# Window attention with group norm: the output projection in three fp32r passes instead of one fp32 matmul

**Profiler page.** How to read it: one execution, slowest core, us unless ns; L and a number is a source line. 1 busy time by engine, 2 the same in 40 slices (tenths; PEclk the granted TensorE clock), 3 DMA queues, 4 the chain that set the end, 5 groups by cost and what they waited for, 6 DMA issues and landing times. The chain is left out here.

```text
span 658.7 us, 41713 instructions; the slowest of 8 cores (651.7 to 658.7 us)
## 1 busy us (share of the span) xinstructions
PE 586.1 (89%) x19086; PEld 504.9 (77%) x19086; DVE 529.9 (80%) x463; ACT 458.5 (70%) x642; POOL 540.1 (82%) x276
## 2 busy tenths in 40 slices
PE   0964088999999999999999999999999999999985
PEld 0653057888888888888888888888888888888863
DVE  1977856788888888888888888888888888888872
ACT  0000016888888888888888888888888888888861
POOL 8002003999999999999999999999999999999982
PEclk9976588999999999999999999999999999999996
DMA  8999900010222222222222222211111111111112
GB/s 246 329 328 327 336 19 1 0 49 35 91 89 86 91 98 98 98 99 98 98 98 98 98 98 98 98 49 49 49 49 49 49 49 49 49 49 49 49 51 100
DMA packets 12557, 64.87 MB, mean 98 GB/s; under 512 B 1392, under 2 KB 2288, under 8 KB 12528
## 3 DMA queue, kind: packets, MB, share of 16 engines
q1 hardware_dynamic: 12528, 64.56, 28.1%
HBM read 38.86 MB, written 25.69 MB: 98 GB/s over the span
## 5 line engine op out<-in xcount | busy, mean ns | idle before, releaser
L293 POOL TENSOR_TENSOR att<-expd,rden 128x1568 f32<-128x1568 f32 x64 | 226.4, 3538 | 0.0
L646 DVE TENSOR_REDUCE smax<-ps_scores 128x392 f32<-128x1568 f32 x64 | 114.7, 1792 | 70.2 <-PE ps_scores L477 70.2
L662 DVE RECIPROCAL rden<-den 128x392 f32<-128x392 f32 x64 | 166.0, 2594 | 3.1 <-POOL den L286 2.9
L259 POOL TENSOR_TENSOR xn_low<-pixels,xn_high 128x784 fp32r<-128x784 f32 x64 | 119.8, 1872 | 41.8 <-ACT xn_high L313 41.8
L279 POOL TENSOR_TENSOR half<-expd 128x784 f32<-128x784 f32 x64 | 119.6, 1869 | 19.9 <-ACT expd L379 14.2
L477 PE MATMUL ps_scores<-queries,keys 32*64 32x49 f32 x8448 | 103.0, 231 | 21.3 <-issue 9.0
L477 PEld LDWEIGHTS ps_scores<-queries,keys 32*64 32x64 f32 x8448 | 96.3, 132 | 29.4 <-issue 29.4
L498 PE MATMUL ps_out<-att_out,w_proj 128*128 128x392 f32 x278 | 116.6, 505 | 2.0 <-PEq L502 2.0
L653 DVE TENSOR_TENSOR expd<-smax,ps_scores 128x1568 f32<-128x1568 f32 x64 | 114.4, 1787 | 2.2
L490 PEld LDWEIGHTS ps_out<-att,values 49*32 49x32 f32 x8448 | 82.8, 106 | 26.6 <-issue 26.6
L490 PE MATMUL ps_out<-att,values 49*32 49x49 f32 x8448 | 91.9, 214 | 7.7 <-issue 4.0
(11 more groups left out here) (64 smaller groups left out, 780.0 us busy)
## 6 DMA issues: line engine op xcount, KB each, us to landing
pixels<-x SPq DMA_DIRECT2D x47, 784.0 KB, 19.0
out<-pixels SPq DMA_DIRECT2D x31, 784.0 KB, 4.0
pixels<-x SPq DMA_DIRECT2D x4, 196.0 KB, 21.6
out<-pixels SPq DMA_DIRECT2D x2, 392.0 KB, 2.6
w_qkv<-w_qkv_t SPq DMA_DIRECT2D x1, 192.0 KB, 8.2
w_proj<-w_proj_t SPq DMA_DIRECT2D x1, 64.0 KB, 8.2
group<-group_mean SPq DMA_DIRECT2D x1, 64.0 KB, 8.6
```

The source lines that it names most:

```text
L259: pool.tensor_tensor(xn_low[:, u % RING, :], unit_pixels(u), plain(xn_high[:, u % RING, :]), ALU.subtract).then_inc(s_low, 1)
L293: pool.tensor_tensor(att[:, u % RING, :, :], expd[:, u % EXPS, :, :], rden[:, u % 2, :].unsqueeze(1).broadcast_to([P, NH, PN]), ALU.mult). ...
L646: dve.tensor_reduce(smax[:, :], ps_s[:, :, 0:PN].rearrange("p h n -> p n h"), AX.X, ALU.max).then_inc(s_max, 1)
L662: dve.reciprocal(rden[:, u % 2, :], den[:, u % 2, :]).then_inc(s_r, 1)
```

**Starting point.**

| | before |
|---|---|
| median of 3 runs | 659.64 us (658.64 to 729.04) |
| profiled execution | 660.58 us, span of its slowest core 658.7 us |
| busy, share of the span | PE 586.1 us (89%), POOL 540.1 (82%), DVE 529.9 (80%), ACT 458.5 (70%) |
| busy in the 100 us from 300 to 400 us | PE 98.31, POOL 97.43, DVE 85.62, ACT 84.27 us |
| granted TensorE clock, 134 to 600 us | 1.00 |
| fp32r passes in sequence (q and k) | start 0.17 to 0.18 us apart |
| DVE subtraction of the maximum, 128x1568 | 1787 ns |
| DVE residual add, 128x392 | 567 ns, two per unit |
| DVE idle, 200 to 600 us | 46.3 us in 47 waits for the scores, longest 1.0 us |

**Computes.**

```python
x = x + _L0_conv_ref(_gn(x), w_qkv, w_proj)      # x: 8 x 128 x 224 x 224, fp32

# _gn: group norm, 32 groups of 4 channels, over a whole image
# _L0_conv_ref: attention in windows of 7 x 7, 4 heads of 32 channels
qkv = jnp.einsum('bcxy,oc->boxy', xw, w_qkv).reshape(Bwin, 3 * C, N)   # N = 49
...
scores = jnp.einsum('bnhd,bmhd->bnmh', q, k) * scale
attn = jax.nn.softmax(scores, axis=-1)
out = jnp.einsum('bnmh,bmhd->bnhd', attn, v)
...
out = jnp.einsum('bchw,oc->bohw', out, w_proj)
```

**Patch.** The projection reads a high and a low part (both fp32r) of the weights and of the attended values, and adds up high x high, low weights x high, high weights x low. ScalarE makes the high part with the copy that it made before, now ahead of the next unit's high part of the pixels. VectorE makes the low part, PSUM minus high part, between the reciprocal and the maximum, and it now signals `s_o`. The weights are split once at the start. GpSimd clears one tile more of 128x1568.

```diff
+            pool.wait_ge(s_ph, 1)
+            pool.tensor_tensor(w_proj_low[:, :], w_proj[:, :], plain(w_proj_high[:, :]),
+                               ALU.subtract).then_inc(s_pl, 1)
...
+            act.wait_ge(s_w, 48)
+            act.activation(w_proj_high[:, :], w_proj[:, :], ACT.Copy).then_inc(s_ph, 1)
...
                 act.wait_ge(s_p[1], LEAD_P[1] + u - 1)
-                act.activation(att_out[:, u % 2, :, :, :].rearrange("p a j n -> p j a n"),
+                act.activation(att_high[:, u % 2, :, :, :].rearrange("p a j n -> p j a n"),
                                ps_o[:, :, 0:PN].rearrange("p j (a n) -> p j a n", n=N),
-                               ACT.Copy).then_inc(s_o, 1)
+                               ACT.Copy).then_inc(s_oh, 1)
...
-                   (normalise, -2), (next_high_part, 2), (copy_attended, -4), (exp, -1),
+                   (normalise, -2), (copy_attended, -4), (next_high_part, 2), (exp, -1),
...
             def project(u, o):
-                tokens = att_out[:, u % RING, :, :, :].rearrange("p a j n -> p (a j n)")
-                pe.matmul(ps_o[:, o, 0:TOK], w_proj[:, :], tokens[:, o * TOK:(o + 1) * TOK],
-                          start=True, stop=True).then_inc(s_p[o], 1)
+                def tokens(part):
+                    flat = part[:, u % RING, :, :, :].rearrange("p a j n -> p (a j n)")
+                    return flat[:, o * TOK:(o + 1) * TOK]
+
+                pe.matmul(ps_o[:, o, 0:TOK], w_proj_high[:, :], tokens(att_high), start=True, stop=False)
+                pe.matmul(ps_o[:, o, 0:TOK], w_proj_low[:, :], tokens(att_high), start=False, stop=False)
+                pe.matmul(ps_o[:, o, 0:TOK], w_proj_high[:, :], tokens(att_low), start=False,
+                          stop=True).then_inc(s_p[o], 1)
...
+            def low_of_attended(u):
+                dve.wait_ge(s_oh, u + 1)
+                dve.wait_ge(s_p[1], LEAD_P[1] + u - 1)
+                dve.tensor_tensor(att_low[:, u % 2, :, :, :].rearrange("p a j n -> p j a n"),
+                                  ps_o[:, :, 0:PN].rearrange("p j (a n) -> p j a n", n=N),
+                                  plain(att_high[:, u % 2, :, :, :]).rearrange("p a j n -> p j a n"),
+                                  ALU.subtract).then_inc(s_o, 1)
...
             steps([(add_first_residual, -5), (add_second_residual, -5), (reciprocal, -2),
-                   (max_of_heads, 0), (subtract_max, 0)])
+                   (low_of_attended, -4), (max_of_heads, 0), (subtract_max, 0)])
```

More of the change, by code:

```diff
@@ L50, in window_attention_groupnorm_kernel @@
     COEF_STEPS = 2
-    PADS = 14
+    PADS = 15
     LEAD = 2
@@ L72, in window_attention_groupnorm_kernel @@
         w_proj = sb("w_proj", [P, C])
+        w_proj_high = sb("w_proj_high", [P, C], FP32R)
+        w_proj_low = sb("w_proj_low", [P, C], FP32R)
         w_high = sb("w_high", [P, 2, C], FP32R)
@@ L105, in window_attention_groupnorm_kernel @@
         rden = sb("rden", [P, 2, PN])
-        att_out = sb("att_out", [P, 2, PAIRS, 2, N])
+        att_high = sb("att_out_high", [P, 2, PAIRS, 2, N], FP32R)
+        att_low = sb("att_out_low", [P, 2, PAIRS, 2, N], FP32R)
         ps_s = pb("ps_scores", [P, NH, BANK])
@@ L131, in window_attention_groupnorm_kernel @@
         s_bias = sem("bias_copied")
+        s_ph = sem("output_weights_high_ready")
+        s_pl = sem("output_weights_low_ready")
+        s_oh = sem("attended_high_ready")
         s_xh = sem("unit_high_ready")
@@ L247, in _ @@
             pool.memset(att[:, :, :, :], 0.0).then_inc(s_pad, 1)
-            pool.memset(att_out[:, :, :, :, :], 0.0).then_inc(s_pad, 1)
+            pool.memset(plain(att_high[:, :, :, :, :]), 0.0).then_inc(s_pad, 1)
+            pool.memset(plain(att_low[:, :, :, :, :]), 0.0).then_inc(s_pad, 1)
             pool.memset(plain(w_high[:, :, :]), 0.0).then_inc(s_pad, 1)
@@ L313, in high_part @@
                 act.activation(xn_high[:, u % RING, :], unit_pixels(u), ACT.Copy).then_inc(s_xh, 1)
+            act.wait_ge(s_w, 48)
+            act.activation(w_proj_high[:, :], w_proj[:, :], ACT.Copy).then_inc(s_ph, 1)
             for u in range(RING):
                 high_part(u)
-            act.wait_ge(s_w, 48)
             act.wait_ge(s_cp, 1)
@@ L523, in _ @@
             pe.wait_ge(s_w, 48)
+            pe.wait_ge(s_pl, 1)
             pe.wait_ge(s_pad, PADS)
```

**Effect.** Change in run time: -1.3%.

The changed kernel took 651.01 us (median of 4 runs, 650.74 to 651.68) against 659.89 us before (median of 4): ratio 0.9873, 95% interval 0.9854 to 0.9893, so 1.3% faster. The chip has a second, slower state that lengthens some executions, one of the four before among them (729.04 us); medians here are over all executions, ratios leave the slow ones out, and without that one the median before is 659.64 us, so the gain is 8.6 us. The profiled execution's slowest core spans 648.9 us, before 658.7 us. No core of it goes at another clock than before in the steady part: 1.00 from 134 to 600 us in both.

What follows compares the result with a forecast made beforehand. The prediction took VectorE to become the bound at 8.50 us a round: 63 rounds at +0.07 us give +4.4 us, the last three units some +2.5, sum about 666.5 us. Predicted 666 us, range 657 to 677.

Steps and rivals of the forecast that it cites:

- TensorE alone would pace a round at 8.19 us: On TensorE, three fp32r passes take 0.54 us instead of 0.66, giving back 0.24 us per unit, 15 us less in all.
- VectorE becomes the bound at 8.50 us: VectorE's round with the added subtraction: 3.69 + 0.04 + 1.01 + 3.76 = 8.50 us, without a gap.
- The price of the subtraction: VectorE's added subtraction of 128x784: estimated 0.97 us, 1.01 with the hand-over, exactly filling its gap before the maximum.
- The gain on TensorE turns into a wait of its attend for the residual adds: TensorE's attend would wait for VectorE's residual adds; 63 rounds at +0.07 us give +4.4 us.
- The other way out, a round of 8.2 us and 645 us: With early copy and scores and a much shorter subtraction, round falls towards 8.2 us; over 2% faster had chance 0.05.
- The copy is there before VectorE is free, if ScalarE goes on in the new order: High part ready about 3.55 us after the residual start, before VectorE is free at 3.73, if ScalarE is free by then.
- The last units cost some 2.5 us more: Last three units run in series through one PSUM tile, each with one more subtraction and shorter projections: some +2.5 us.

**Why the prediction was wrong.**

The forecast was 666 us, 657 to 677, with a 5% chance of more than 2% faster; the kernel took 651.0 against 659.9 us.

**The main cause of the outcome.** TensorE bounded the kernel before, at 8.43 us a round (a round is one unit of 16 windows), and the three fp32r passes took 0.24 us a round off it (two projections, each 0.66 us before and 0.53 to 0.54 after). The round fell by 0.15 us to 8.28, where GpSimd, with no gap left between its operations, binds; VectorE's new subtraction fitted into the time in which it had waited for the scores. Over 63 rounds the 0.15 us are some 9.6 of the 10.1 us by which the stretch from the first to the last maximum got shorter; 1.6 us were given back at the end. With the passes alone, VectorE's subtraction taken out, the kernel took 650.6 us against 660.7 before; with the subtraction alone, the fp32 projection kept, 664.6; with ScalarE's new order alone 658.8 against 659.0.

**TensorE alone would pace a round at 8.19 us: the number is right.** In the changed kernel the round is 8.28 us and TensorE's attend waits about 0.10 us of it, which leaves some 8.18. When GpSimd was relieved of half of its subtraction for the low part of the pixels, the round became 8.19 us. That TensorE alone sets this round is not shown: the chain through the residual adds, the attend, the copy and VectorE is as long there.

**VectorE becomes the bound at 8.50 us: wrong, and this is the step that failed.** The price of the subtraction was right where it has to wait for its input (0.97 us estimated, 0.97 us measured with the fp32 projection in place). The sum around it was not. It added the recorded durations and 0.04 us of hand-over to the reciprocal and to the subtraction, but what comes behind these two starts before their record has ended: the reciprocal records 2.60 us and is followed after 2.52, the subtraction, now 0.91 us long, after 0.83. The forecast had 2.63 and 1.01 for these two, 0.29 us a round too much; from its 8.50 us that leaves 8.21. The 1.10 us that it had from residual to reciprocal hold a wait as well: with VectorE held up by neither the projection nor GpSimd they are 0.95, so VectorE's own round is about 8.06 us. With the operation taken out VectorE idled 1.0 us a round and the round hardly moved, 8.26 us. The Trainium skill, page "Perfetto Trace Analysis", section "Optimizing Scalar/DVE Operations", says that the profiled overhead of an operation of ScalarE or VectorE is about twice the time for which it keeps the engine busy, because the half that is the write acknowledgement overlaps with the next instruction; the trace agrees in kind, with 0.08 us of overlap.

**The gain on TensorE turns into a wait of its attend for the residual adds: the wait came, for another reason and smaller.** In every round read of the changed kernel the attend starts 0.14 or 0.15 us after the adds have ended, and on average 0.37 us after the last pass of q and k, before 0.27. So this wait took 0.10 us a round, where the forecast had 0.31 (8.50 less 8.19). What made the adds late is not VectorE's own work but GpSimd: VectorE waits some 0.2 us a round for GpSimd's sum ahead of the reciprocal, and GpSimd's four operations of a round go end to end in 8.28 us, 99.1 of 100 us busy. Taking one of the three passes out of the projection left 651.5 us; taking half of GpSimd's subtraction away brought the round down to 8.19 us and the time to 0.982 of that before, where the changed kernel stands at 0.987.

**The other way out, a round of 8.2 us and 645 us: close in the number, not in its condition.** The forecast named GpSimd and TensorE as the next bounds at 8.2 us. It asked for a subtraction much shorter than estimated; it measured 0.91 to 0.97 us against 0.97, and the round fell all the same. GpSimd's 8.28 instead of 8.2 us are 5 us over 63 rounds.

**The copy is there before VectorE is free, if ScalarE goes on in the new order: right.** In the changed kernel the copy ends at 309.08 us and the subtraction, behind the reciprocal, starts at 309.30. With the old order put back in the changed kernel it took 668.5 us, with 17.5 us of VectorE's time from 200 to 600 us lost to waiting for the copy.

**The last units cost some 2.5 us more: right in kind, too high.** It was 1.6 us. The subtraction alone, with the fp32 projection kept, cost 3.3 us there, and the passes alone 0.1. Why the two together cost 1.6 is not shown: the granted TensorE clock falls in these last units, to 0.50 in the last 8 us of the kernels before and after, but to 0.76 in the last 7 us of the one with the subtraction alone, so their ends cannot simply be added up.

**What to carry to other kernels.**

In a round where several engines are 97 to 98% busy, take the length of each engine's round from start to start of operations that do not wait, not from durations with a hand-over added: some 0.4 us over VectorE's operations of a round decided here between a bound at 8.50 us and one of 8.06 that does not bind. Then the new round is the largest of these rounds, and a gain on the engine that binds is capped by the runner-up, here 0.15 of 0.24 us. A wait that shows on one engine can have its cause two engines further: TensorE waited for VectorE's adds, and VectorE for GpSimd's sum. Work put into an idle gap is free only if its input is ready when the gap begins; an order of copies that is worth nothing by itself decided between 651 and 668.5 us.

**What the runs showed of the hardware.**

An fp32 projection of 128x128 on 392 columns held TensorE 0.66 us, three fp32r passes of the same size 0.53 us, at a granted clock of 1.00. On VectorE the operation behind the reciprocal, and the one behind the new subtraction, starts 0.08 us before the record ahead has ended when it does not wait; the residual add behind the subtraction of the maximum starts 0.14 us after that record has ended (311.94 + 1.79 to 313.88), in all these kernels. The same subtraction of 128x784 shows 0.91 us behind another operation and 0.97 us after a wait.
